# Adding routed expert results in DRAM with accumulating indirect writes

**Profile.** One profiled execution on the slowest core, in us unless ns is written; L12 is line 12 of the kernel. 1 busy time (PEld: TensorE's weight loads), 2 busy tenths in 40 slices (PEclk: granted clock), 3 DMA queues, 4 the chain that ended last, 5 costly groups with the idle time before them and its releaser, 6 DMA issues.

```text
span 278.4 us, 6283 instructions
## 1 busy us (share of the span) xinstructions
PE 241.9 (87%) x1558; PEld 201.6 (72%) x1558; DVE 185.9 (67%) x786; ACT 157.1 (56%) x365; POOL 171.0 (61%) x212
## 2 busy tenths in 40 slices
PE   7787989999999999887999999999997999978440
PEld 7565667867677777655899999999995999867210
DVE  3968796887777886846665665566556999830460
ACT  2316676675758586645665666666564577750041
POOL 3532157876867667676777776666655788873120
PEclk9979999999999999999999999999999999999675
DMA  6995011212121213375333333333227934211912
GB/s 185 345 382 101 20 48 61 66 49 69 59 66 50 76 39 108 92 182 132 105 88 100 96 101 88 81 93 93 68 75 228 265 100 124 87 34 37 267 38 75
DMA packets 42658, 30.43 MB, mean 109 GB/s; under 512 B 4824, under 2 KB 39262, under 8 KB 42624
## 3 DMA queue, kind: packets, MB, share of 16 engines
q1 hardware_dynamic: 36496, 20.77, 27.4%
q0 software_dynamic: 4544, 8.47, 9.3%
q10 hardware_dynamic: 1584, 0.79, 1.1%
HBM read 15.35 MB, written 13.47 MB: 104 GB/s over the span
## 4 chain that ended last, share of the span: by engine, by line
PE 22%; issue 12%; POOL 11%; DMA 6%; DVE 2%; ACT 2%; SPq 1%; POOLq 1%; ACTq 0%; DVEq 0%
POOL ys_dram L422 10%; PE bank L1232 6%; DMA rows<-ys_dram 4%; PE bank L1140 3%; PE bank L1141 3%; PE bank L1142 3%; PE bank L1221 3%; DMA ys_dram<-ysb,xin 2%; PE bank L1119 2%; PE bank L1260 1%; POOL rstd L354 1%; DMA xin<-xs_dram 1%; PE bank L1104 1%; ACT rows L461 1%; DVE ysb L867 1%
## 5 line engine op out<-in xcount | busy, mean ns | idle before, releaser
L422 POOL DMA_INDIRECT ys_dram<-ysb,xin x78 | 77.5, 993 | 33.1 <-issue 26.9
L370 POOL DMA_INDIRECT xs_dram<-rows,pos x64 | 65.2, 1019 | 29.1 <-issue 17.8
L861 DVE TENSOR_TENSOR hid_r<-bank,silu_r 128x256 f32<-128x256 f32 x78 | 32.9, 422 | 33.9 <-ACT silu_r L515 33.5
L1232 PEld LDWEIGHTS bank<-w_raw,hT 128*128 128x128 f32 x312 | 46.6, 190 | 8.1 <-issue 1.4
L1232 PE MATMUL bank<-w_raw,hT 128*128 x312 | 47.5, 274 | 1.0 <-DVE ysb L867 1.0
L354 POOL TENSOR_TENSOR rstd<-vareps,neg_half 128x4 f32<-128x4 f32 x24 | 24.7, 1032 | 37.0 <-DVE vareps L567 17.2
L515 ACT ACTIVATE silu_r<-bank 128x256 f32<-128x256 f32 x78 | 29.8, 382 | 17.8 <-PE bank L1142 17.8
L446 ACT ACTIVATE hT<-bank 128x256 f32<-128x256 f32 x78 | 29.9, 384 | 15.4 <-PE bank L1221 15.1
L1140 PE MATMUL bank<-w_hi,xt_hi 128*128 x78 | 37.5, 480 | 1.0 <-DVE xt_lo L756 0.8
L1221 PE MATMUL bank<-ident,hid_r 128*128 128x128 f32 x156 | 29.9, 274 | 1.8 <-DVE hid_r L861 1.8
L1141 PE MATMUL bank<-w_hi,xt_lo 128*128 x78 | 30.8, 395 | 0.0
(11 more groups left out here) (162 smaller groups left out, 488.5 us busy)
## 6 DMA issues: line engine op xcount, KB each, us to landing
xin<-xs_dram SPq DMA_DIRECT2D x78, 65.0 KB, 1.9
w_raw<-experts_in SPq DMA_DIRECT2D x9, 384.0 KB, 7.0
rows<-ys_dram SPq DMA_DIRECT2D x13, 256.0 KB, 4.6
x_all<-x_in SPq DMA_DIRECT2D x8, 256.0 KB, 5.3
rows<-rows SPq DMA_DIRECT2D x8, 256.0 KB, 2.7
out<-x_all SPq DMA_DIRECT2D x7, 256.0 KB
ys_dram<-ysb,xin POOLq DMA_INDIRECT x78, 2.3
xs_dram<-pad_rows SPq DMA_DIRECT2D x16, 65.0 KB
```

Source lines behind the costliest of these rows:

```text
L370: pool.indirect_dma_start(xs_dram[group_of(a)][:, :], bass.IndirectOffsetOnAxis(pos[a % 2][:, c, k:k + 1], 0), rows[k][:, g, :], None).the ...
L422: pool.indirect_dma_start(ys_dram[:, :], bass.IndirectOffsetOnAxis(xin[j % XR][:, IDX:IDX + 1].bitcast(U32), 0), ysb[j % YR][:, :], None, ...
L861: dve.tensor_tensor(hid_r[j % 2][:, :], r_gu[j % 3][:, H:GU], silu_r[j % 2][:, :], ALU.mult).then_inc(rhid_done, 1)
L1232: last = pe.matmul(r_y[j % 2][:, 0:D], hT[j % 3][:, h * P:(h + 1) * P], wd, start=h == 0, stop=h == HH - 1)
```

**Starting point.**

| | before |
|---|---|
| three executions, median (lowest to highest) | 279.05 us (276.75 to 279.57) |
| the profiled execution's time | 280.09 us |
| its span in the trace | 278.4 us |
| PE busy | 241.9 us (87%), 1558 instructions |
| DVE busy | 185.9 us (67%), 786 instructions |
| ACT busy | 157.1 us (56%), 365 instructions |
| POOL busy | 171.0 us (61%), 212 instructions |
| indirect writes of results (L422) | 78, 993 ns each |
| indirect writes of rows (L370) | 64, 1019 ns each |
| DMA moved | 30.43 MB, mean 109 GB/s |

**Task.**

```python
x = L0_attn_x
x = _layernorm(x + _L0_attn_ref(x, ...), axis=-1)     # linear attention, 4 heads of 32
x = _layernorm(x + _L0_ffn_ref(x, ...), axis=-1)

def _L0_ffn_ref(x, w_router, Wg, Wu, Wd, sg, su, sd):
    xf = x.reshape(-1, d)
    probs = softmax(einsum('td,ed->te', xf, w_router))
    topw, topi = top_k(probs, 2); topw = topw / sum(topw)
    comb = sum(topw[..., None] * one_hot(topi, 8), axis=1)
    shared = einsum('th,dh->td', silu(xf @ sg.T) * (xf @ su.T), sd)
    h1 = silu(einsum('td,ehd->teh', xf, Wg)); h2 = einsum('td,ehd->teh', xf, Wu)
    routed = einsum('te,ted->td', comb, einsum('teh,edh->ted', h1 * h2, Wd))
    return (routed + shared).reshape(b, s, d)
```

**Change tried.** The rows of `ys_dram` are first written by plain stores: the first half (choice 0) with the shared expert's result, the second half (choice 1) with the token's own row. The routed results are then added there by the indirect writes. What is loaded back are two parts, each with a routed result in it, so one addition per batch remains before the last norm; the matmuls that added parts for the last two batches, and those that ran ahead of them, are gone. The first four tile loads are issued ahead of the last batch's second copy, and the steps of group 0's last norm come two tiles later.

```diff
-        LAST_AT = GT[0] + 7
-        WARM = 30
+        LAST_AT = GT[0] + 9
+        AHEAD = 4
...
-            for a in range(B):
+            def second_copy(a):
                 sp.wait_ge(x1_done, C * (a + 1))
                 if a >= 2:
                     sp.wait_ge(twin_done[a % 2], 16 * (a // 2))
                 g = slice(a * C, (a + 1) * C)
                 sp.dma_start(rows[1][:, g, 0:D], rows[0][:, g, 0:D]).then_inc(twin_done[a % 2], 16)
-                if a == GROUPS[0][-1] + 2:
-                    store_pads(0)
-            rows_landed(0)
-            for j in range(NT):
+                sp.dma_start(ys_view[1, a], rows[0][:, g, 0:D]).then_inc(begun[group_of(a)], 16)
+
+            def store_shared(a):
+                sp.wait_ge(base_done, a + 1)
+                sp.dma_start(ys_view[0, a], base[:, a * C:(a + 1) * C, :]).then_inc(begun[group_of(a)], 16)
...
+            for a in range(B - 1):
+                second_copy(a)
+                if a >= 1:
+                    store_shared(a - 1)
+                if a == GROUPS[0][-1] + 2:
+                    store_pads(0)
+            rows_landed(0)
+
+            for j in range(AHEAD):
+                load_tile(j)
+            second_copy(B - 1)
+            store_shared(B - 2)
+            for j in range(AHEAD, NT):
+                if j == XR:
+                    store_shared(B - 1)
+                    store_pads(1)
+                if j == GT[0]:
+                    rows_landed(1)
+                load_tile(j)
...
@@ gpsimd
+                if place(j)[1] == 0:
+                    pool.wait_ge(begun[place(j)[0]], 16 * K * len(GROUPS[place(j)[0]]))
                 pool.indirect_dma_start(ys_dram[:, :], bass.IndirectOffsetOnAxis(xin[j % XR][:, IDX:IDX + 1].bitcast(U32), 0),
-                                        ysb[j % YR][:, :], None, bounds_check=K * T - 1, oob_is_err=False)\
+                                        ysb[j % YR][:, :], None, bounds_check=K * T - 1, oob_is_err=False, compute_op=ALU.add)\
                     .then_inc(y_stored[j % YR], 16)
@@ vector
-            def base_sum(a):
+            def keep_shared(a):
                 g = slice(a * C, (a + 1) * C)
                 dve.wait_ge(ysh_done, a + 1)
-                dve.tensor_tensor(base[:, g, :], py[:, :].rearrange("p (c d) -> p c d", c=C), rows[0][:, g, 0:D], ALU.add)\
-                   .then_inc(base_done, 1)
+                dve.tensor_copy(base[:, g, :], py[:, :].rearrange("p (c d) -> p c d", c=C)).then_inc(base_done, 1)
...
-            def half_sum(b):
...
-            def whole_sum(b):
...
-            def whole_sum_pe(b):
...
+            def last_sum(b):
                 g = slice(b * C, (b + 1) * C)
+                dve.wait_ge(batch_loaded[b], 16 + 16 * K)
+                dve.tensor_tensor(base[:, g, :], y_in[0][:, b, :, :], y_in[1][:, b, :, :], ALU.add).then_inc(res3_done, 1)
...
@@ tensor
-            pe.wait_ge(ysb_done, NT)
-            for _ in range(WARM):
-                pe.matmul(banks[7][:, 0:P], ident[:, :], ident[:, :], start=True, stop=True)
-            for b in GROUPS[1][1:]:
-                pe.wait_ge(batch_loaded[b], 16 + 16 * K)
-                for k in range(K):
-                    last = pe.matmul(banks[b - FIRST][:, :].rearrange("p (c d) -> p c d", c=C), ident[:, :], y_in[k][:, b, :, :],
-                                     start=k == 0, stop=k == K - 1)
-                last.then_inc(part_done, 1)
```

More of the change, by code:

```diff
@@ L201, in build @@
         ysh_done, base_done = sem("ysh_done"), sem("base_done")
+        begun = [sem(f"begun{q}") for q in range(2)]
         count_done, count_copied, over_done, tiles_done = sem("count_done"), sem("count_copied"), sem("over_done"), sem("tiles_done")
@@ L213, in build @@
         hT_done, hT_copied, ry_done, ysb_done = sem("hT_done"), sem("hT_copied"), sem("ry_done"), sem("ysb_done")
-        half_done, part_done, res3_done, st3_done, mv3_done = sem("half_done"), sem("part_done"), sem("res3_done"), sem("st3_done"), sem("mv3_done")
+        res3_done, st3_done, mv3_done = sem("res3_done"), sem("st3_done"), sem("mv3_done")
         ve3_done, rstd3_done, nb3_done, out_ready = sem("ve3_done"), sem("rstd3_done"), sem("nb3_done"), sem("out_ready")
-        out_stored, half_loaded, half_ready = sem("out_stored"), sem("half_loaded"), sem("half_ready")
+        out_stored, half_ready = sem("out_stored"), sem("half_ready")
         block = ctx.enter_context(nc.Block())
@@ L287, in load_results @@
                 for k in range(K if b in GROUPS[0] else 1):
-                    done = half_loaded if b == FIRST else batch_loaded[b]
-                    sp.dma_start(y_in[k][:, b, :, :], ys_view[k, b]).then_inc(done, 16)
+                    sp.dma_start(y_in[k][:, b, :, :], ys_view[k, b]).then_inc(batch_loaded[b], 16)
             def results_landed(n):
@@ L304, in _, with load_tile @@
                 sp.dma_start(rows[1][:, g, 0:D], rows[0][:, g, 0:D]).then_inc(twin_done[a % 2], 16)
-                if a == GROUPS[0][-1] + 2:
-                    store_pads(0)
-            rows_landed(0)
-            for j in range(NT):
+                sp.dma_start(ys_view[1, a], rows[0][:, g, 0:D]).then_inc(begun[group_of(a)], 16)
+            def store_shared(a):
+                sp.wait_ge(base_done, a + 1)
+                sp.dma_start(ys_view[0, a], base[:, a * C:(a + 1) * C, :]).then_inc(begun[group_of(a)], 16)
+            first_rows = {}
+            def load_tile(j):
                 q, n = place(j)
[L312 to L315, removed]
                 if n % PACK == 0:
-                    _, at = nc.values_load_multi_w_load_instructions(
+                    _, first_rows[q] = nc.values_load_multi_w_load_instructions(
                         table[q][1:2, n:min(n + PACK, GT[q])], engines=[SP], min_val=0, max_val=E * CAP[q] + (SPARE - 1) * P,
@@ L321, in _ @@
                     sp.wait_ge(y_stored[(j - XR) % YR], 16 * ((j - XR) // YR + 1))
-                sp.dma_start(xin[j % XR][:, :], xs_dram[q][bass.ds(at[n % PACK], P), :]).then_inc(xin_loaded[j // 2 % (XR // 2)], 16)
+                sp.dma_start(xin[j % XR][:, :], xs_dram[q][bass.ds(first_rows[q][n % PACK], P), :])\
+                    .then_inc(xin_loaded[j // 2 % (XR // 2)], 16)
+            for a in range(B - 1):
[16 more added lines that the diff above has]
+                load_tile(j)
                 if j - GT[0] - XR == 0:
@@ L326, in _ @@
                     load_results(j - GT[0] - XR)
-            for b in GROUPS[0][:-2]:
+            for b in GROUPS[0]:
                 store_out(b)
@@ L332, in _ @@
                 load_results(b)
-            for b in range(FIRST - 2, B - 1):
+            for b in GROUPS[1][:-1]:
                 store_out(b)
@@ L837, in _ @@
                 if ok(i - 2):
-                    base_sum(i - 2)
+                    keep_shared(i - 2)
                 if ok(i):
@@ L926, in _ @@
                 if step == 0:
-                    half_sum(b)
-                if step == 1:
-                    whole_sum(b)
+                    last_sum(b)
                 if step == 2:
```

**Forecast.** TensorE was taken to pace the routed loop at about 1.48 us per tile, GpSimd's writes its end. Terms of 1, 2.5 and 4.5 us off and 1 us added sum to minus 7 us: 272 us, range 267 to 279.

**Outcome.** The kernel now needs 10.0% more time.

| | before | changed |
|---|---|---|
| executions, median (lowest to highest) | 277.9 us (276.26 to 279.57) | 305.54 us (305.33 to 306.29) |
| ratio, with its 95% interval | | 1.0999 (1.0917 to 1.1081) |
| span of the profiled execution | 278.4 us | 303.7 us |
| POOL busy | 171.0 us | 215.3 us |
| PE busy | 241.9 us | 238.9 us |

What follows compares the result with a forecast made beforehand.

Steps and rivals of the forecast that it cites:

- The price of the accumulating write: Fourth term, at the last write: an accumulating write must read its destination, so the last landing, 2.12 us, grows by 1 us.
- The way to slower that the prediction named: In the loop: 0.3 us more GpSimd issue per write, 1.58 us per tile, ending near 288 us; slower by over 1% 0.14.
- First tile loads issued ahead of the last batch's second copy: First term, before the loop: TensorE's 1.14 us wait for the first routed rows shrinks, 1 us off.
- VectorE's stall of 2.76 us in the loop: Second term, at 212.49: norm steps two tiles later give 2.95 us of slack, 2.5 us off GpSimd's end.
- The tail: Third term, after the loop: VectorE's chain of about 2.2 us per batch ends near 265.4 instead of 269.92, 4.5 us off.

**Why the prediction was wrong.**

The main cause: an indirect write that adds keeps GpSimd busy for 1.56 us where a plain one takes 0.98. With the 0.30 us between two of them that is 1.86 us per tile, more than TensorE's 1.48, so the loop of 78 tiles goes at GpSimd's pace, and its stretch from first to last write grew from 114.6 to 148.3 us. With the add alone taken out the kernel took 272.05 us instead of 305.54; with the add out and a memset of 0.67 us on GpSimd behind every write it took 303.55; with twelve result buffers in place of eight, so that VectorE no longer waited for a buffer's write to land, it took 306.32. So what costs is GpSimd's time, and not the landing of the writes. What GpSimd does in the added 0.57 us no run shows.

- *The price of the accumulating write: wrong, and the step that failed.* The prediction charged the add to the DMA, as 1 us more for the last landing, and in its sum nothing to the engine that issues it. The last landing took 2.69 us against 2.12, once; as both count from the start of the issue, the longer issue is all of this difference, and behind the issue both took 1.14 us. The issue took 0.57 us more, 78 times over. The trace before held the warning: GpSimd idled only 0.38 to 0.6 us between two writes in the middle of the loop, of which 0.30 is always there between two writes in a row, so its room was about 0.2 us per tile, and none in the first sixteen and the last twenty tiles.
- *The way to slower that the prediction named: the right mechanism, too small and too unlikely.* It said that GpSimd might need 0.3 us more per write and end near 288 us, within a 14% chance of slower. It was 0.57 us. Its sum doesn't close either: 17 us more less 4.5 is 291.6 us from 279.05, and 77 steps of 1.58 us with five powers (GpSimd's part of a norm) of about 1 us make 126.5 us, 12 us above the 114.6 and not 17. As measured, a stretch of 33.7 us more, less 2.2 us won ahead of it and 6.2 us behind it, is the 25.3 us by which the span grew.
- *First tile loads issued ahead of the last batch's second copy, 1 us: right in direction.* TensorE's wait of 1.14 us for the first routed rows was 0.76 us in the changed kernel, and it was gone in the four other runs with these loads. The first write started 2.2 us earlier, but 1.8 of them were there before TensorE came to that wait: its router matmuls began at 116.91 us against 118.71. Over the five runs with these loads the first write started 0.9 to 2.3 us earlier than before; what moves the part ahead of the wait was not traced.
- *VectorE's stall of 2.76 us in the loop, for the first results loaded back, removed by norm steps two tiles later: right, as the kernel with the add taken out shows.* There VectorE waited for loaded results only once, 9.1 us in the tail, and first to last write took 112.0 us, 2.6 us less than before, where 2.5 was predicted. In the changed kernel the same wait became 8.62 us, since GpSimd is several tiles behind when the first results are wanted. This cost nothing by itself: GpSimd went on without a gap from its backlog. These are VectorE's rows around it (start us, us; in brackets the idle time before):

```profile
222.82 0.41 DVE L778 TENSOR_TENSOR xt_lo<-bank,xt_hi 128x256 fp32r<-128x256 f32 x1
231.85 0.69 DVE L895 TENSOR_TENSOR base<-rows 128x512 f32<-128x512 f32 x1 [8.62 <-DMA rows<-ys_dram]
```

and POOL's in the same stretch:

```profile
223.47 1.55 POOL L445 DMA_INDIRECT ys_dram<-ysb,xin  x1 [0.30 <-issue]
225.33 1.55 POOL L445 DMA_INDIRECT ys_dram<-ysb,xin  x1 [0.30 <-issue]
227.18 1.55 POOL L445 DMA_INDIRECT ys_dram<-ysb,xin  x1 [0.30 <-issue]
229.04 1.56 POOL L445 DMA_INDIRECT ys_dram<-ysb,xin  x1 [0.30 <-issue]
```

- *The tail, 4.5 us from one addition per batch and no matmuls: right.* From the start of the first sum to VectorE's last statistics it took 11.3 us before and 6.5 us with the change, with the add or without it: 4.7 us less. The batches follow each other on VectorE every 2.1 to 2.2 us, as predicted; timeline of DVE in the changed kernel:

```profile
291.24 0.69 DVE L895 TENSOR_TENSOR base<-rows 128x512 f32<-128x512 f32 x1 [10.49 <-DMA rows<-ys_dram]
...
293.36 0.69 DVE L895 TENSOR_TENSOR base<-rows 128x512 f32<-128x512 f32 x1
...
295.54 0.68 DVE L895 TENSOR_TENSOR base<-rows 128x512 f32<-128x512 f32 x1
```

  The first sum starts 7.0 us after the last write's start, 1.0 us later than before, as the prediction's 1 us for the landing had it, but by other causes: 0.57 us are the longer issue, and the rest fits the sum's now needing both loaded parts. Another 2.5 us of the 6.2 us won from the last write's start to the end were in no term and are luck. They lie behind the last store's issue, where GpSimd's closing drain took 5.66 us instead of 8.16. With twelve result buffers it took 5.82 us; with the add taken out, with the memset in its place, and with adding writes of half the rows about 8.16 us. Why is open.

So the other terms of the sum came out near their sizes. With the add alone taken out the kernel took 6.8 us less than the kernel before (272.05 against 278.85 us), where the terms without the 1 us for the landing come to 8; that this is also the 272 us of the forecast, which has that 1 us in it, is in part chance. One price, not looked for on the engine that pays it, turned a gain of 7 us into a loss of 28.

The Trainium skill, page "DMA: Bandwidth & Descriptors", section "SWDGE vs HWDGE vs iDMA", says that accumulating during a DMA is for GpSimd's queue only; by that rule the work can't be handed to SyncE or ScalarE. No run here tried another queue. The same page of the Trainium skill, section "Anatomy of one DMA — SWDGE (gpsimd) path", says that descriptor generation is small and that many descriptors can be emitted before their cost shows. By number of rows this trace agrees, with about 2.2 ns per row; that the adding form costs GpSimd 0.57 us more the page does not lead one to expect, and here the measurement decides.

**What to carry to other kernels.**

An operation moved into an indirect DMA is not free work: first ask what its form costs the engine that issues it, and compare that with the idle time this engine has per iteration, less the part that is always there (here 0.38 to 0.6 us of gaps, of which 0.30 us never goes). A wait that the profile puts down to a DMA landing may be the issuing engine's backlog; more buffers that change nothing, or the same time spent on that engine with plain transfers, tell the two apart. Where a gain sits in a short tail and its price in a loop, multiply the price by the trips before weighing them: here 0.57 us times 78, less the 0.2 us of room per tile in the middle of the loop, against 4.7 us.

**What the runs showed of the hardware.**

- An indirect write of 128 rows of 512 bytes took GpSimd 0.98 us plain and 1.56 us with an add. The profile counts 32 packets for a plain one (4,544 for 142 writes) and 144 for an adding one (13,280 less 64 x 32, over 78). The packets are not the greater part of the price: with 64 rows there were 80 of them ((8,288 - 64 x 32) / 78), and the write still took 1.41 us. If the 0.14 us saved are all put down to the 64 packets fewer, the 112 more of an adding write explain 0.25 of its 0.57 us (an estimate).
- The median time from issue to landing was 3.3 us with the add against 2.3 before. Counted from the start of the issue, as the chain does, 0.57 us of the 1.0 us are the longer issue. The last write of the loop landed 1.14 us after the end of its issue in both kernels.
- TensorE's granted clock was 1.00 of full speed (2.4 GHz) from 140 to 215 us of the changed kernel, although TensorE was busy for only 69.07 of those 75 us. After TensorE had waited 7.5 us for VectorE, it was 0.50 (1.2 GHz) from 232.9 to 236 us, and a matmul of L1139 took 0.78 us there against 0.49 ahead of the wait. GpSimd went on starting a write every 1.86 us through it, so the lower clock shows no cost in this kernel.
